# Splitting a row tile into two fp16 halves: a step of 16 in the source instead of a step of 128 in the output

## What was changed

Both views that the split uses change their order of iteration. Before, the 2048 elements of a row are read in order and written with a step of 128 fp16 elements (256 bytes). After, they are written in order, and the source is read with a step of 16 fp32 elements (64 bytes), 128 of them for each of 16 slices. `y_part` is also the second input of line 664, so that one is read with the step of 128 before and in order after. The same values land in the same places; sizes, waits and order of work are the same.

```diff
         def y_part(g, i, part):
-            return y_parts(g, i)[:, part].rearrange("p (t q) -> p q t", t=T)
+            return y_parts(g, i)[:, part].rearrange("p (t q) -> p t q", t=T)
 
         def by_slice(row):
-            return row.rearrange("p (q t) -> p q t", t=T)
+            return row.rearrange("p (q t) -> p t q", t=T)
```

## The program it belongs to

```python
def fake_quant(x, scale, zp):
    q = jnp.clip(jnp.round(x / scale + zp), 0.0, 255.0)
    return (q - zp) * scale

x = x + jnp.matmul(fake_quant(_layernorm(x), x1_scale, x1_zp), fake_quant(ctx_4096, x2_scale, x2_zp))
w = _block_dequantize_3bit(weight_q3, weight_norm).reshape(2048, 2048)
x = x + jnp.einsum('bsi,oi->bso', _layernorm(x), w) + bias
```

## Where the time went without the edit

| | |
|---|---|
| time, median of 3 runs | 1051.96 us (1050.12 to 1052.04) |
| profiled execution | 1051.16 us |
| span in its profile | 1049.3 us |
| TensorE (PE) busy | 969.6 us, 92% |
| VectorE (DVE) busy | 612.1 us, 58% |
| ScalarE (ACT) busy | 328.3 us, 31% |
| ACT line 420, 16 passes | about 9.5 us each |
| DVE line 664, 16 passes | about 9.3 us each |

### Profiler output for the unedited kernel

One profiled execution on the slowest core, in us unless ns is written; L12 is line 12 of the kernel. 1 busy time (PEld: TensorE's weight loads), 2 busy tenths in 40 slices (PEclk: granted clock), 3 DMA queues, 4 the chain that ended last, 5 costly groups with the idle time before them and its releaser, 6 DMA issues.

```text
span 1049.3 us, 12697 instructions
## 1 busy us (share of the span) xinstructions
PE 969.6 (92%) x4856; PEld 444.3 (42%) x4856; DVE 612.1 (58%) x961; ACT 328.3 (31%) x150; POOL 1.6 (0%) x10
## 2 busy tenths in 40 slices
PE   1899999999886295999999999999999999999998
PEld 0454444444332142544444444444444444444443
DVE  6868756667679557879377762652743735624111
ACT  4777653323644312213333303303213123030000
POOL 0000000000000000000000000000000000000000
PEclk9899999999988697999999999999999999999999
DMA  8899877898555642121355533424525334324110
GB/s 320 311 358 354 301 235 255 287 320 295 201 100 116 113 103 70 48 73 40 121 141 132 139 73 117 123 46 134 128 52 140 76 104 120 77 67 95 52 48 30
DMA packets 131460, 155.17 MB, mean 148 GB/s; under 512 B 76000, under 2 KB 78048, under 8 KB 127200
## 3 DMA queue, kind: packets, MB, share of 16 engines
q1 hardware_dynamic: 50208, 102.26, 31.6%
q10 hardware_dynamic: 81216, 52.43, 18.8%
HBM read 104.34 MB, written 33.55 MB: 131 GB/s over the span
## 4 chain that ended last, share of the span: by engine, by line
PE 79%; DVE 7%; issue 5%; ACT 4%; DMA 4%; ACTq 0%; SPq 0%; DVEq 0%
PE acc L1011 20%; PE acc L1012 20%; PE acc L1013 20%; PE acc L981 15%; ACT full L420 2%; PE acc L986 1%; DMA yT<-full 1%; DVE full L664 1%; ACT full L363 1%; DVE W L712 1%; DVE bn_x L566 1%; DMA x_scratch<-resid 1%; DMA W<-in_x 1%; ACT full L371 1%; PE psC L966 1%
## 5 line engine op out<-in xcount | busy, mean ns | idle before, releaser
L1011 PE MATMUL acc<-W,yT 128*128 128x512 f16 (+1 forms) x1024 | 388.3, 379 | 0.0
L1012 PE MATMUL acc<-W,yT 128*128 128x512 f16 (+1 forms) x1024 | 388.1, 379 | 0.0
L1013 PE MATMUL acc<-W,yT 128*128 128x512 f16 (+1 forms) x1024 | 388.1, 379 | 0.0
L981 PE MATMUL acc<-W 128*128 128x512 f16 x1024 | 237.6, 387 | 9.0 <-DVE resid L629 8.7
L888 DVE SCALAR_TENSOR_TENSOR resid<-acc,drv,resid 128x512 f32<-128x512 f32 x64 | 48.1, 751 | 259.1 <-PE acc L1013 257.6
L981 PEld LDWEIGHTS acc<-W 128*128 (+1 forms) x1024 | 99.2, 99 | 131.7 <-issue 26.3
L1013 PEld LDWEIGHTS acc<-W,yT 128*128 128x128 f16 x1024 | 100.2, 98 | 120.9 <-issue 0.3
L1011 PEld LDWEIGHTS acc<-W,yT 128*128 128x128 f16 x1024 | 100.3, 98 | 120.5
L1012 PEld LDWEIGHTS acc<-W,yT 128*128 128x128 f16 x1024 | 100.2, 98 | 120.5
L420 ACT ACTIVATE rows<-scratch,small 128x2048 f16<-128x2048 f32 x6 | 57.1, 9512 | 162.5 <-DMA yT<-rows 162.5
L420 ACT ACTIVATE rows<-full,small 128x2048 f16<-128x2048 f32 x6 | 57.0, 9505 | 154.9 <-DMA yT<-rows 140.0
(11 more groups left out here) (100 smaller groups left out, 538.6 us busy)
## 6 DMA issues: line engine op xcount, KB each, us to landing
yT<-in_ctx ACTq DMA_DIRECT2D x26, 1024.0 KB, 7.6
resid<-in_x SPq DMA_DIRECT2D x64, 256.0 KB, 5.6
x_scratch<-resid SPq DMA_DIRECT2D x64, 256.0 KB, 4.9
resid<-x_scratch SPq DMA_DIRECT2D x64, 256.0 KB, 4.0
out<-resid SPq DMA_DIRECT2D x64, 256.0 KB, 2.4
W<-in_x SPq DMA_DIRECT2D x8, 1024.0 KB, 9.5
W<-in_x ACTq DMA_DIRECT2D x8, 1024.0 KB, 7.4
yT<-in_ctx SPq DMA_DIRECT2D x6, 1024.0 KB, 13.5
```

The costliest lines, as they stand in the source:

```text
L981: nc.tensor.matmul(acc[i][:, :], u1T_rows(s // NC, r, None)[:, t * P:(t + 1) * P], u2[:, s % 2, t, :], start=(t == 0), stop=False)
L1011: nc.tensor.matmul(acc[bank][:, :], yh, wh, start=(t == 0), stop=False)
L1012: nc.tensor.matmul(acc[bank][:, :], yh, wl, start=False, stop=False)
L1013: last = nc.tensor.matmul(acc[bank][:, :], yl, wh, start=False, stop=(t == T - 1))
```

## A guess before measuring

It took the stretch from 277 to 364 us, where TensorE starves during the first four tiles' splits, as what can move the end. About 36.5 us of gains less 2 to 3 us gave 34 us: 1018 us, range 1008 to 1034.

## Timing with the edit

New time over old: 0.9709, so faster.

The changed kernel takes 1021.79 us (median of 4 runs, 1018.27 to 1024.55) against 1052.0 us before (4 runs, 1050.12 to 1052.26): 30.2 us less, a ratio of 0.9709 with a 95% interval of 0.9677 to 0.974. The profiled execution took 1024.55 us, with a span of 1022.7 us.

The account below looks back on a forecast made before the run.

Parts of the forecast that it names:

- The writes were taken for the price, not the step as such: Split passes: the step in the writes costs, since ScalarE reads in order and still pays; a stepped read should be cheaper.
- Passes of 3 us: Each changed split pass, 9.5 us before, was estimated at 3 us, between 2.1 and 4.5, with a small stepped-read price.
- The sum by terms: Gains of the first four tiles' path from 277 to 364 us, together about 36.5 us before program-order waits.
- Tile 0: ScalarE's and VectorE's split passes for the first row tile: gives back 2 x 6.4 us.
- Tile 1: Its two passes and 1.35 us between shrink below the first tile's transpose; its own transpose starts about 11 us sooner.
- Tile 3: ScalarE's and VectorE's split passes for the last of the first four row tiles: gives back another 2 x 6.4 us.
- The 2 to 3 us taken off for waits by program order: Deduction from the summed gain of about 36.5 us for waits that the program order makes.
- Splits that TensorE hides behind its own work: Last twelve row tiles, second product: TensorE has no gap from 440 us, so faster splits are worth nothing.
- At 2.1 us a pass the gain was put at 40 us: Fast end of the pass estimate on the first four tiles' path: 2.1 us a pass gives 40 us, 4.5 gives 30.
- two transposes of 12 to 13 us: Transposes in the first four tiles' stretch, 12 to 13 us each, claimed to stay on the path.
- That both engines' passes count: From 277 to 364 us the path runs through six changed passes: ScalarE's and VectorE's for tiles 0, 1 and 3.
- The way to the other side: Stepped fp32 read dearer than stepped fp16 write, say 12 us; six passes add 15 us, to 1067 us; slower 0.04.

## Afterwards

### Why the prediction was right, and where it missed

It forecast 1018 us, with 1008 to 1034. The changed kernel takes 1021.8 us, 30.2 less than before, where 34 were forecast. The main cause is the one forecast: a split pass that writes with a step takes 9.3 to 9.5 us where one that reads with a step takes 3.6 to 3.9, and six such passes stood on the path of 102 us that starts at the first split and ends when VectorE unpacks the next weights. TensorE starves in it: from 277 to 364.5 us it was busy 50.7 of 87.5 us. That path is now 69.4 us, and what follows it is as long as before (670.0 and 671.0 us). Changing only the first four of sixteen row tiles gave 1021.1 us against 1053.0. Changing only the other twelve gave 1052.1.

- **The writes were taken for the price, not the step as such.** Right. With the step of 128 left in place but moved from the output to the source, the passes fell from 9.3 and 9.5 us to 3.7 and 3.9 us. With a step of 16 in the output and long runs the passes stayed at 8.9 and 9.1 us. The prediction's ground was that ScalarE's pass, which only writes with a step, takes as long as VectorE's, which also reads its second input with one. That showed that the write alone was enough for the price. It did not show how much of a read's price hides under it.
- **Passes of 3 us were estimated.** Too low: 3.8 to 3.9 us on ScalarE and 3.6 on VectorE, still inside the 2.1 to 4.5 given. In order both ways they take 2.09 and 2.29 us, so a source step of 64 bytes costs 1.75 and 1.3 us a pass.
- **The sum by terms.** Its path was the right one: ScalarE's and VectorE's passes for tiles 0, 1 and 3, with a transpose between them. Tile 0 was to give back 12.8 us and gave 10.9. Tile 1, where the transpose of tile 0 becomes the longer way, was to give 11 and gave 11.3. Tile 3 was to give 12.8 and gave 11.4. The transpose of tile 1 was taken as unchanged and took 1.2 us more. From the first split pass to the unpacking of the second weight chunk this is 32.6 us, by the two traces, against 36.5 in the sum. Four passes that each save 0.7 to 0.8 us less than estimated are most of the difference. (These are two single executions; the medians differ by 30.2 us.) The 2 to 3 us taken off for waits by program order have no piece of their own in the trace; they made up by luck for part of the pass that was too fast.
- **Splits that TensorE hides behind its own work were taken as worth nothing.** Right. With the last twelve row tiles alone in the new order VectorE and ScalarE lost about 5.7 us in each of 24 passes, and the ratio was 0.9987 (0.9962 to 1.0011). From 440 to 640 us TensorE stayed busy all the time.
- **At 2.1 us a pass the gain was put at 40 us.** Wrong. With no step on either side the passes took 2.09 and 2.29 us, and the time was 1023.0 us, no less than with the change. The prediction had taken two transposes of 12 to 13 us as the fixed pieces of the path. With these passes all four stand end to end (10.75, 13.33, 13.18 and 20.40 us), since each waits for the one before. The third took 6.9 us with the change and held nothing up; the last took 13.4 us with the change, and 20.4 where it ran beside the load of the bias. A forecast of 1015 us made for that kernel before it ran missed for the same reason. So the change already took all that faster passes were seen to give here.
- **That both engines' passes count.** Right: with the new order on ScalarE alone the kernel took 1037.5 us against 1052.0, about half the gain. The other half came when VectorE's pass was changed too, since the engines take a tile one after the other.
- **The way to the other side**, a stepped fp32 read dearer than a stepped fp16 write (12 us a pass), did not occur. Even at a source step of 512 bytes the passes took 3.7 and 3.9 us.

The Trainium skill, SBUF — State Buffer, in its note on SBUF cachelines under "Door 1: The DMA port swizzle", says that consecutive accesses to one 16-byte line run at full bandwidth and that each crossing to a new line pays a penalty. By that rule both the old write and the new read pay, at every element. The traces agree for the reads: 3.85 us at 64 bytes and 3.93 at 512, against 2.09 in order. They agree that a write pays too, at 32 bytes as at 256, but the same crossing costs 7.0 to 7.4 us a pass on the write side of ScalarE, four times what it costs on the read side. Here the measurement decides, and it is the side that made the gain.

What stays open is why a stepped write is that dear. The step was varied, but not the output's type, so nothing here tells whether it is the fp16 width or the step alone.

### What to carry to other kernels

When a pass must regroup data, put the step on the side that is read and write in order: here 3.6 to 3.9 us in place of 9.3 to 9.5 for 128x2048. Before counting the gain, look for the stretch in which the bottleneck engine waits for such passes. Here four row tiles of sixteen held all of it. Then count every piece that runs beside the passes (here four transposes that wait for one another), because such a piece sets the time once the passes shrink.

### What was not expected of the hardware

- Run length and size of the step, changed together, made next to no difference to a stepped read: 128 runs of 16 elements with a step of 512 bytes took 3.93 us on ScalarE, 16 runs of 128 with 64 bytes 3.85.
- VectorE and ScalarE pay nearly the same for a stepped write (9.3 and 9.5 us at 256 bytes, 8.9 and 9.1 at 32), though they are different engines with different passes in order (2.29 and 2.09 us).
- Two passes that write with a step of 256 bytes, one on each engine and begun at the same time, took 10.80 and 10.59 us where each alone takes 9.5 and 9.3. With a step of 32 bytes two such passes side by side took 9.09 and 8.86 us, no more than alone. The cause is open.
- A DMA transpose of one row tile's two halves (128x4096 fp16) took 6.7 us from issue to landing in most of the second product. In the busy stretch of the first four tiles it took 11.2 to 14.9 us before the change and 6.9 to 14.6 us after it, and 20.4 us where the bias load ran beside it.
